# A two-layer graph and expert network: neighbour mean over product rows, expert rows loaded at once, last norm on ScalarE, first expert gather behind shared turns

**Profiler page.** One profiled execution on the slowest core, in us unless ns is written; L12 is line 12 of the kernel. 1 busy time (PEld: TensorE's weight loads), 2 busy tenths in 40 slices (PEclk: granted clock), 3 DMA queues, 4 the chain that ended last, 5 costly groups with the idle time before them and its releaser, 6 DMA issues.

```text
span 2974.1 us, 39670 instructions
## 1 busy us (share of the span) xinstructions
PE 2128.1 (72%) x10562; PEld 1702.2 (57%) x10562; DVE 1742.6 (59%) x4161; ACT 1108.1 (37%) x2947; POOL 2006.1 (67%) x1998
## 2 busy tenths in 40 slices
PE   4367768775777777778999999806555555749990
PEld 3245545554555555567889999804343333739980
DVE  7678988884777778883422222255554444564337
ACT  1486556653566666633233333220000000213333
POOL 2777767775777777777767777447777777027655
PEclk9588877777777777878999999958998877769995
DMA  5455455533555555324211111166333334312225
GB/s 135 123 134 131 127 127 134 135 96 96 131 135 135 133 135 136 90 61 142 85 56 39 38 37 39 55 209 201 103 103 103 103 103 97 101 54 72 71 64 171
DMA packets 211595, 315.02 MB, mean 106 GB/s; under 512 B 65825, under 2 KB 157044, under 8 KB 211092
## 3 DMA queue, kind: packets, MB, share of 16 engines
q0 software_dynamic: 84048, 198.89, 24.8%
q1 hardware_dynamic: 126342, 113.20, 12.8%
q10 hardware_dynamic: 990, 0.41, 0.1%
HBM read 276.44 MB, written 36.29 MB: 105 GB/s over the span
## 4 chain that ended last, share of the span: by engine, by line
PE 34%; POOL 10%; DVE 5%; issue 4%; DMA 4%; ACT 1%; SPq 0%; DVEq 0%; POOLq 0%
PE bank L1798 11%; PE bank L1915 10%; POOL arena L2194 10%; PE bank L1866 3%; PE bank L1879 3%; PE bank L2252 3%; DMA arena<-norm_table,arena 2%; PE bank L1826 1%; PE bank L1901 1%; PE bank L2219 1%; DMA arena<-pair_rows 1%; PE bank L1818 1%; DVE x_nodes L2425 0%; DVE ln_stats L2273 0%; DMA norm_table<-arena 0%
## 5 line engine op out<-in xcount | busy, mean ns | idle before, releaser
L685 POOL DMA_INDIRECT arena<-table,arena x830 | 806.4, 972 | 332.8 <-issue 233.4
L823 PE MATMUL bank<-arena 128*128 128x264 f32 x1660 | 609.1, 514 | 188.2 <-DVE arena L1062 122.2
L823 PEld LDWEIGHTS bank<-arena 128*128 128x128 f32 x1660 | 382.3, 249 | 299.9 <-DVE arena L1037 87.6
L1341 POOL DMA_INDIRECT sorted_places<-edge_value,edge_place x391 | 418.9, 1071 | 119.2 <-issue 119.2
L2194 POOL DMA_INDIRECT arena<-norm_table,arena x415 | 405.5, 977 | 138.1 <-issue 118.2
L2252 PE MATMUL bank<-arena 128*128 128x258 f32 x830 | 270.1, 481 | 184.9 <-DMA arena<-norm_table,arena 179.6
L1721 ACT ACTIVATE arena<-bank,arena 128x128 f32<-128x128 f32 x704 | 201.3, 369 | 380.1 <-PE bank L1798 380.1
L1798 PE MATMUL bank<-arena 128*128 128x128 f32 x2816 | 337.4, 276 | 0.2 <-DVE arena L2122 0.2
L2252 PEld LDWEIGHTS bank<-arena 128*128 128x128 f32 x830 | 186.6, 235 | 261.6 <-DMA arena<-norm_table,arena 221.2
L2347 DVE TENSOR_TENSOR arena<-arena,bank 128x258 f32 x415 | 175.9, 424 | 273.4 <-PE bank L2252 242.4
L1062 DVE TENSOR_TENSOR arena<-arena,bank 128x264 f32 x830 | 313.5, 423 | 31.6 <-PE bank L823 27.6
(11 more groups left out here) (320 smaller groups left out, 3114.2 us busy)
## 6 DMA issues: line engine op xcount, KB each, us to landing
arena<-local_rows SPq DMA_DIRECT2D x206, 128.0 KB
arena<-in_L_ffn_w SPq DMA_DIRECT2D x32, 512.0 KB, 10.2
arena<-table,arena POOLq DMA_INDIRECT x830
arena<-pair_rows SPq DMA_DIRECT2D x48, 256.0 KB, 4.4
arena<-in_L_ffn_W1p SPq DMA_DIRECT2D x8, 1024.0 KB, 12.1
arena<-in_L_ffn_W2p SPq DMA_DIRECT2D x8, 1024.0 KB, 12.4
arena<-norm_table,arena POOLq DMA_INDIRECT x415
table<-arena SPq DMA_DIRECT2D x48, 132.0 KB, 2.0
```

What stands on the lines that cost most here:

```text
L685: g_.indirect_dma_start(out=ring[:, c % (RING * G), :], out_offset=None, in_=tables[layer], in_offset=bass.IndirectOffsetOnAxis(ap=item_sr ...
L823: p.matmul(bank[SUM_BANKS[i % 4]][:, 0:ROW], sum_hot[:, (g % 3) * G + k, :], ring[:, i % (RING * G), :], start=True, stop=True).then_inc(s ...
L1341: g.indirect_dma_start(out=sorted_places, out_offset=bass.IndirectOffsetOnAxis(ap=edge_at[0:n, c:c + 1], axis=0), in_=edge_value[0:n, c:c ...
```

**Old kernel.**

| what | value |
|---|---|
| median of 3 runs | 2977.61 us (2972.95 to 2982.35) |
| profiled execution, own time | 2975.39 us |
| its span | 2974.1 us |
| busy PE / PEld | 2128.1 / 1702.2 us |
| busy DVE / ACT / POOL | 1742.6 / 1108.1 / 2006.1 us |
| granted TensorE clock, mean | 0.83 of full speed |
| DMA | 315.02 MB, mean 106 GB/s |

**Reference program.**

```python
def _L1_gnn_ref(x, W1, b1, W2, b2, edge_index):      # x is layernorm(x)
    dst, nbr = edge_index[0], edge_index[1]          # edge_index = [src, dst]
    agg = segment_sum(x[nbr], dst, num_segments=n)
    cnt = segment_sum(ones, dst, num_segments=n)
    mean = agg / maximum(cnt, 1.0)[:, None]
    return x @ W1.T + b1 + mean @ W2.T + b2

def _L1_ffn_ref(x, ...):                             # x is layernorm(x)
    topk_vals, topk_idx = top_k(x @ gate_w + gate_b, 2)
    topk_w = softmax(topk_vals)
    h = relu(einsum('bsh,ehf->bsef', x, w1) + b1)
    expert_out = einsum('bsef,efh->bseh', h, w2) + b2
    moe = sum(topk_w[..., None] * take(expert_out, topk_idx))
    y = x + moe
    return (y - mean(y)) / sqrt(var(y) + 1e-5) * gamma + beta
```

**Modification.**

- The neighbour mean is taken over rows that are already multiplied by `W2`: each normed row is turned, multiplied and evicted to `t_rows`, and these go to `norm_table`. After the sums, one VectorE operation multiplies a tile's sum by the reciprocal count and adds it to `x`. The statistics and norms for the second router go by four groups of tiles (`NODES`), the rows of one group between the operations of the next.
- `picked` has a buffer for each of the 25 tiles, so the loads of expert rows wait for no buffer; so has `y` in the last block, and its first 8 loads are issued ahead of the pairs. Outputs are stored behind all loads.
- The last norm's subtract and scale is one ScalarE operation per tile, with a bias `shift` that VectorE computes by group.
- The first expert gather of the first expert block waits for the last turn of the shared expert's rows in place of the last add of its output.
- The loads of the mean's biases stand behind the pair loads, and the turned weights are copied between groups 1 and 0 of the norm.

```diff
+    def token_rows_vector(v, layer, n):
...
+        v.wait_ge(root_ready, (LN_FIRST, LN_GRAPH)[layer] + n + 1)
...
-        m.picked = arena.take(PICKS, 2, D)
-        m.y = arena.take(YS, D)
+        m.picked = arena.take(NT, 2, D)
+        if layer == 1:
+            arena.used = 0
+            m.y = arena.take(NT, D)
...
     def pairs_sync(q, layer, j):
-        if j >= PICKS:
-            q.wait_ge(pair_added, layer * NT + j - PICKS + 1)
-        q.dma_start(m.picked[0:n, j % PICKS, :, :], rows[j, 0:n, :, :]).then_inc(picked_landed[j % PICKS], 16)
+        q.dma_start(m.picked[0:n, j, :, :], rows[j, 0:n, :, :]).then_inc(picked_landed[j // 2], 16)
...
     def experts_gpsimd(g, layer):
         if layer == 0:
-            g.wait_ge(x_shared, NT)
+            g.wait_ge(shared_turned, 2 * NT)
...
     def experts_scalar(a, layer):
         if layer == 1:
-            ln_root(a, LN_GRAPH)
-            tokens_scalar(a, 1, range(NT))
+            for n, nodes in enumerate(NODES):
+                part = rstd[:, nodes[0]:nodes[-1] + 1]
+                a.wait_ge(var_ready, LN_GRAPH + n + 1)
+                a.activation(part, part, ACT.Sqrt).then_inc(root_ready, 1)
+                tokens_scalar(a, 1, nodes)
...
     def pairs_scalar(a, layer):
+        for n in range(NGR + 2):
+            rows = table_scalar(a, GROUPS[n - 2]) if layer == 0 and n >= 2 else iter(())
+            for j in GROUPS[n] if n < NGR else ():
                 wait_picked(a, layer, j)
+                pair = m.picked[:, j, :, :]
                 for k in range(2):
+                    o = a.activation(pair[:, k, :], pair[:, k, :], ACT.Copy, scale=m.pair_w[:, k, j:j + 1])
                 o.then_inc(pair_scaled, 1)
+                next(rows, None)
+            if 1 <= n <= NGR:
+                part = rstd[:, GROUPS[n - 1][0]:GROUPS[n - 1][-1] + 1]
+                a.wait_ge(var_ready, first + n)
                 a.activation(part, part, ACT.Sqrt).then_inc(root_ready, 1)
+            for _ in rows:
+                pass
+            if layer == 1 and n >= 2:
+                last_scalar(a, n - 2)
+
+    def last_scalar(a, n):
+        a.wait_ge(shift_ready, shift_ready_from + n + 1)
+        for j in GROUPS[n]:
+            y = spaces[1].y[:, j, :]
+            a.activation(y, y, ACT.Identity, bias=shift[:, j:j + 1], scale=rstd[:, j:j + 1]).then_inc(scaled_in, 1)
...
     def experts_vector(v, layer):
         else:
-            ln_stats(v, LN_GRAPH, lambda j: v.wait_ge(x_graph, x_graph_value[j]))
-            v.wait_ge(x_graph, 3 * NT)
-            for i in range(NT):
...
-                ln_row(v, m.tok[:, i % 4, :], i).then_inc(token_row, 1)
+            rows = iter(())
+            for n in range(NNG):
+                mean_nodes_vector(v, n, rows)
+                rows = token_rows_vector(v, 1, n)
+            for _ in rows:
+                pass
...
     def mean_sync(q):
+        for j in range(NT):
+            pairs_sync(q, 0, j)
         for n, name in ((0, "L1_gnn_b1"), (1, "L1_gnn_b2")):
-            q.dma_start(b12[:, n, :], dr[name].partition_broadcast(P)).then_inc(mean_w_landed, 16)
-        for i in range(NT + 2 * PICKS):
...
+            q.dma_start(b12[:, n, :], dr[name].partition_broadcast(P)).then_inc(mean_b_landed, 16)
+        for j in range(NT):
+            n = rows_of(j)
+            q.wait_ge(table_kept, j + 1)
+            q.dma_start(norm_table[j * P:j * P + n, :], t_rows[0:n, j % 4, :]).then_inc(norm_landed[j % 4], 16)
...
+    def mean_turned_scalar(a, j):
+        a.wait_ge(turned_psum, 2 * (j + 1))
+        if j >= 2:
+            a.wait_ge(own_psum, j - 1)
+        a.activation(n_T[:, j % 2, :], bank[j % 2][:, 0:K * P], ACT.Copy).then_inc(turned_T, 1)
+
+    def table_scalar(a, nodes):
+        for j in range(nodes[0], nodes[-1] + 2):
+            if j <= nodes[-1]:
+                mean_turned_scalar(a, j)
+            if j > nodes[0]:
+                i = j - 1
+                a.wait_ge(own_psum, i + 1)
+                if i >= 4:
+                    wait_table_written(a, i - 4)
+                a.activation(t_rows[:, i % 4, :], bank[2 + i % 2][:, 0:D], ACT.Copy).then_inc(table_kept, 1)
+            yield
...
     def mean_tensor(p):
...
         p.wait_ge(wT_ready, 2)
+        for j in range(NT + 1):
+            if j < NT:
+                p.wait_ge(norm_row, j + 1)
+                turn_mean_tensor(p, j, n_rows[:, j % 4, :])
+            if j:
+                product_tensor(p, j - 1)
...
-        for i in range(NT + 2):
-            if 1 <= i <= NT:
-                p.wait_ge(mean_row, i)
-                turn_mean_tensor(p, NT + i - 1, means[:, (i - 1) % 4, :])
-            if i >= 2:
-                product_tensor(p, NT + i - 2)
...
     def mean_vector(v):
         for n in range(NGR + 1):
             if n < NGR:
                 group_stats(v, 0, n, lambda j: x[:, j, :])
+            if n == 1:
+                mean_weights_vector(v)
             if n:
                 group_root(v, 0, n - 1)
                 for j in GROUPS[n - 1]:
+                    if j >= 4:
+                        v.wait_ge(turned_psum, 2 * (j - 3))
+                    ln_row(v, n_rows[:, j % 4, :], j).then_inc(norm_row, 1)
...
+    def mean_nodes_vector(v, n, rows):
+        nodes = NODES[n]
+        for j in nodes:
+            v.wait_ge(x_graph, 2 * j + 2)
+            v.scalar_tensor_tensor(x[:, j, :], sums[:, j, 0:D], r_cnt[:, j:j + 1], x[:, j, :], ALU.mult,
+                                   ALU.add).then_inc(x_graph, 1)
+            if j > nodes[0]:
+                v.wait_ge(x_graph, x_graph_value[j - 1])
+                vo(v.bn_stats(stats[:, j - 1, :], x[:, j - 1, :]))
+                next(rows, None)
+                next(rows, None)
+        for _ in rows:
+            pass
...
+        group_variances(v, nodes)
...
     def last_sync(q):
         q.wait_ge(second_psum, qi(1, NTILES[1] - 1))
+        for j in range(NT + Y_AHEAD):
             if j < NT:
                 n = rows_of(j)
+                q.dma_start(m.y[0:n, j, :], token_rows[1][j * P:j * P + n, :]).then_inc(picked_landed[j // 2], 16)
+            if j >= Y_AHEAD:
+                pairs_sync(q, 1, j - Y_AHEAD)
+        for j in range(NT):
+            n = rows_of(j)
+            q.wait_ge(y_free, j + 1)
+            q.dma_start(out[j * P:j * P + n, :], x[0:n, j, :]).then_inc(out_landed, 16)
...
     def last_vector(v):
             if 1 <= n <= NGR:
                 group_root(v, 1, n - 1)
-                for j in GROUPS[n - 1]:
-                    y = m.y[:, j % YS, :]
-                    v.tensor_scalar(y, y, mean_var[:, j, 0:1], rstd[:, j:j + 1], ALU.subtract,
-                                    ALU.mult).then_inc(scaled_in, 1)
+                part = slice(GROUPS[n - 1][0], GROUPS[n - 1][-1] + 1)
+                v.scalar_tensor_tensor(shift[:, part], mean_var[:, part, 0], -1.0, rstd[:, part], ALU.mult,
+                                       ALU.mult).then_inc(shift_ready, 1)
```

More of the change, by code:

```diff
@@ L158, in build @@
     rstd = sbuf("ln_rstd", [P, NT])
+    shift = sbuf("ln_shift", [P, NT])
     item_tile_row = sbuf("item_tile_row", [1, NI], I32)
@@ L425, in build @@
     LN_GRAPH = LN_PICKS + NGR
-    LN_LAST = LN_GRAPH + 1
+    LN_LAST = LN_GRAPH + NNG
     def ln_stats(v, use, tile_ready):
@@ L994, in nodes_vector @@
         vo.wait()
-        part = slice(nodes[0], last + 1)
+        part = slice(nodes[0], nodes[-1] + 1)
         v.tensor_scalar(rstd[:, part], mean_var[:, part, 1], EPS, None, ALU.add).then_inc(var_ready, 1)
-    def token_rows_vector(v, n):
+    def token_rows_vector(v, layer, n):
         nodes = NODES[n]
         part = slice(nodes[0], nodes[-1] + 1)
-        v.wait_ge(root_ready, LN_FIRST + n + 1)
+        v.wait_ge(root_ready, (LN_FIRST, LN_GRAPH)[layer] + n + 1)
         vo(v.reciprocal(rstd[:, part], rstd[:, part]))
@@ L1006, in token_rows_vector @@
             if j >= 4:
-                v.wait_ge(token_turned, 2 * (j - 3))
-                v.wait_ge(token_landed[j % 4], 16 * slot_count(0, j - 4, 4))
-            ln_row(v, spaces[0].tok[:, j % 4, :], j).then_inc(token_row, 1)
+                v.wait_ge(token_turned, 2 * (layer * NT + j - 3))
+                v.wait_ge(token_landed[j % 4], 16 * slot_count(layer, j - 4, 4))
+            ln_row(v, spaces[layer].tok[:, j % 4, :], j).then_inc(token_row, 1)
             yield
-        if n == 0:
+        if layer == 0 and n == 0:
             for c in range(2):
@@ L1451, in build @@
     n_T = arena.take(2, K * P)
-    means = arena.take(4, D)
+    t_rows = arena.take(4, D)
     r_cnt = arena.take(NT)
@@ L1506, in build @@
     tout_ready = sem("expert_output_ready")
-    picked_landed, picked_landed_from = local_landed + x_landed, local_counts + [16, 16, 32]
+    picked_landed = local_landed + x_landed + table_landed + [stream_written]
+    picked_landed_from = local_counts + [16, 16, 32] + [table_value(1, max(range(i, NT, FB))) for i in range(FB)]
```

(62 more changed lines are left out.)

54 lines of the change are left out of this document (12 added, 42 removed).

**Effect.** Run time went down by 0.96%.

The changed kernel took 2951.18 us (median of 4 runs, 2948.21 to 2954.63) beside 2979.98 us of the kernel before: ratio 0.9904, 95% interval 0.9876 to 0.9931. In a later session it took 2952.24 us beside 2975.55, ratio 0.9918 (0.9900 to 0.9936). The profiled execution took 2954.63 us, with a span of 2953.3.

A forecast was written before the change was run, and what follows sets the result against it. The prediction took no engine to bound the whole kernel, but chains across engines around the change. Sum: 2977.6 - 31 + 6 - 4 - 11 = 2937.6 us, range 2920 to 2956.

The forecast's parts named there:

- The gather stretch between: Neighbour gathers, issued by GpSimd: count and size of gathers stay, so the stretch should keep its length.
- The product pass and the statistics leave the stage behind the sums: Last neighbour sum to second router's scores: 73 us becomes some 42, with scaled adds and grouped statistics; gain 31 us.
- The same product ahead of the gathers: Before the first neighbour gather: product over rows ends near 1992, first gather moves from 1990.2 to near 1996; cost 6 us.
- the strongest way to slower: Ahead of gathers: tile steps one after another, some 3 us; first gather 40 us late, kernel 2990 us; slower: 0.02.
- One help that the forecast named: Ahead of the gathers: loading all expert rows at once makes the scalings continuous, 3.50 us for 8.
- The first expert gather behind the last shared turn: First expert block: the gather starts before the last shared add, TensorE gets its tile about 4 us sooner.
- The closing norm: Last stage: less VectorE work, no buffer waits, GpSimd becomes the limit with bubbles between groups; gain 11 of 77 us.
- The forecast's two savings: Closing norm: 14.3 us leave VectorE for ScalarE, and loads no longer wait for buffers; gain 11 us for the stage.

**Why the prediction was right in sign and range, and where its sum missed.**

The forecast was 2937.6 us, 40 less than before, with 2920 to 2956 as its range. The kernel took 2951.2, in the range but 14 above the centre. The main cause of the gain is that the weight product and most of the norm's statistics left the stage between the last neighbour sum and the second router's scores: it fell from 72.4 to 43.3 us, for 8.1 us more ahead of the gathers. The gather stretch between kept its length, as forecast (542.6 and 543.2 us). Four terms:

**The product pass and the statistics leave the stage behind the sums: forecast 31 us, measured 29.1.** The mechanism was right: a scaled add per tile in place of the product, and statistics by groups while earlier groups go through the router. With the product ahead but the statistics taken over all tiles at once, the stage took 52.0 us, so leaving out the pass is 20.5 us of it, not the 31.7 that the pass lasted: the scaled adds that replace it take 10.0 us. The grouping, which runs statistics while TensorE works on the router's rows, is the other 8.6. What is left is mostly TensorE's pass over these rows: it starts 5.9 us behind the last sum (2547.84 us) where it started 42.4 us behind it (2575.15), and takes 37.4 us instead of 30.0, at a granted clock of 0.50 (1.2 GHz) in both. TensorE's first row of that pass, in the changed kernel and in the kernel before:

```profile
2547.84 1.12 PE L1840 MATMUL bank<-ident,arena 128*128 128x128 f32 x4 [6.49 <-DVE arena L447]
```

```profile
2575.15 1.12 PE L1818 MATMUL bank<-ident,arena 128*128 128x128 f32 x4 [11.75 <-DVE arena L446]
```

**The same product ahead of the gathers: forecast +6, measured +8.1 (68.0 to 76.1 us).** The net was near, and so was the path: a start near 1946 us behind two groups of tiles, and 1.27 to 1.7 us a tile, against 1948.8 us and 1.8 us measured. That each tile would take some 3 us, the strongest way to slower, did not come. One help that the forecast named was none: the loads of expert rows at once. With these loads held back by six buffers and the product in place, the stage took 74.5 us, so they were worth nothing there. Without the product they matter: with the product put back behind the sums and all loads at once, ahead of the stores to the table, the stage took 57.9 us, against 68.0 before. The product's full price in this place is thus 18.1 us, against 20.5 that its removal gave behind the sums. The move alone is nearly even: with the statistics over all tiles in both, the kernel took 2968.98 us with the product behind the sums and 2966.6 with it ahead. The grouping on top of it is what gains. Whether the statistics could have been grouped with the product left behind the sums was not run. What sets the stage ahead of the gathers is a late start and then a chain: TensorE gets its first row 26 us behind the last expert product, since VectorE takes two groups' statistics first, and then works 44 us (1948.8 to 1992.9) on 25 tiles, handing each to ScalarE and back. Its own waits there were short behind that start; the first gather follows 6 us later, behind the last eviction and store. These lines of the waits of the changed kernel from 1948 to 1994 us show it (us in total, times, longest us; the 19.4 is the wait ahead of the first row):

```profile
PE bank L2250 <- DVE arena L447: 22.3, 4, 19.4
PE bank L2260 <- ACT arena L2226: 5.6, 7, 1.3
```

**The first expert gather behind the last shared turn: forecast 4 us, measured 3.9.** TensorE's first expert product now starts 2.1 us behind the last shared add instead of 6.0, since the gathered tile is already there.

**The closing norm: forecast 11 us, measured 0.8 (78.6 to 77.8), and 1.4 in a second trace.** This is the step that failed, and it is 10 of the 14 us. The forecast counted 14.3 us of VectorE work and waits for buffers as if they lay on the path, and made GpSimd's summed work the new limit, with some bubbles. GpSimd was not that limit: in the changed kernel it waited 18.7 us for gamma's input. The stage runs round a ring: gamma of group n on GpSimd, then in GpSimd's order the pair adds of group n+2, then VectorE's adds and statistics of n+2, and only behind these, in VectorE's order, the scale (or shift) of group n+1, which gamma of n+1 waits for. The first round, from gamma to gamma, takes 11.3 us where VectorE scales and 11.4 where ScalarE does. Two runs show the ring. With subtract and scale back on VectorE the closing stage took 77.3 us, the same. With all work as in the changed kernel and only gamma put one group later in GpSimd's order it took 65.9 us, 11.9 less, and the kernel 0.9880 of the time before (0.9843 to 0.9917); GpSimd's wait for gamma's input fell from 18.7 to 2.9 us. The ring was there before the change: the same waits stand in this part of GpSimd's timeline of the kernel before, where VectorE's scale (L2419) ends them and rounds take 11.3 and 14.4 us (L2387 is gamma, L1670 the pair adds):

```profile
2921.08 4.44 POOL L2387 TENSOR_TENSOR arena<-arena,gamma_beta 128x256 f32<-128x256 f32 x6 [2.98 <-DVE arena L2419]
2925.48 3.99 POOL L1670 TENSOR_TENSOR arena<-arena 128x256 f32<-128x256 f32 x5
2932.38 4.61 POOL L2387 TENSOR_TENSOR arena<-arena,gamma_beta 128x256 f32<-128x256 f32 x6 [2.91 <-DVE arena L2419]
...
2946.77 3.88 POOL L2387 TENSOR_TENSOR arena<-arena,gamma_beta 128x256 f32<-128x256 f32 x5 [2.43 <-DVE arena L2419]
```

The second of these rounds is 3 us longer, and a late load of pairs stands in it, for which ScalarE waited 7.35 us. The forecast's two savings were not nothing, but a later start took them back:

| closing stage, us | last product to first gamma | first gamma to the end | together |
|---|---|---|---|
| before | 25.6 | 53.0 | 78.6 |
| changed | 31.1 | 46.7 | 77.8 |
| changed, subtract and scale back on VectorE | 26.7 | 50.6 | 77.3 |
| changed, gamma one group later | 30.2 | 35.7 | 65.9 |

Behind the first gamma, having the loads early goes with 2.4 us less (53.0 to 50.6), and moving the scale to ScalarE gave 3.9 (50.6 to 46.7). But ScalarE takes up its first scale only behind the pair scalings of the third group, so that the first gamma comes 5.5 us later than before. In the changed kernel the first group's shift (L2451) was ready at 2902.0 us, and its scale (L1773) began at 2905.9:

```profile
2901.86 0.17 DVE L2451 SCALAR_TENSOR_TENSOR ln_shift<-ln_mean_var,ln_rstd 128x6 f32<-128x6 f32 x1
2905.94 3.04 ACT L1773 ACTIVATE arena<-arena,ln_shift,ln_rstd 128x256 f32<-128x256 f32 x6
```

The Trainium skill, in "Perfetto Trace Analysis", section "Optimizing Scalar/DVE Operations", says that moving work from VectorE to ScalarE may make sense if VectorE is saturated. The traces agree by contrast: VectorE was busy for 55.1 of the 78.6 us of the closing stage before, and moving 14.3 us off it bought nothing net.

What stays open is how far the changed kernel is ahead of the one with the product put back: 7.6 us by one trace each, from the last shared add to the end, 12 to 16 us by the ratios. The sign is the same in both.

**What to carry to other kernels.**

In a stage that runs by groups over several engines in fixed order, write the round as a ring before crediting any engine's busy time: which operation of group n waits for which of n+1 only because it stands behind it in one engine's order. Changing that order gained 11.9 us here, where moving 14.3 us of work to an idler engine gained none on balance. And a pass that moves to an earlier stage has to be priced together with the other changes there: the early loads gave 10 us without the moved product and nothing with it, so the two terms may not be added up one by one.

**What the runs showed of the hardware.**

VectorE's add of 128x256 floats from two SBUF operands took 425 ns where GpSimd only issued gathers (the adds of the shared expert's output), but 649 ns on average in the closing stage of the changed kernel, and 733 with the gaps of GpSimd closed; GpSimd's own multiplications by gamma went from 828 to 872 ns. Groups by line over 2896 us to the end, of the changed kernel and then of the one with gamma later:

```profile
L2457 DVE TENSOR_TENSOR x_nodes<-x_nodes,arena 128x256 f32<-128x256 f32 x25 | 14.6, 649 | 0.0
```

```profile
L2425 POOL TENSOR_TENSOR arena<-arena,gamma_beta 128x256 f32<-128x256 f32 x25 | 21.0, 872 | 2.9 <-ACT arena L1774 2.9
L2458 DVE TENSOR_TENSOR x_nodes<-x_nodes,arena 128x256 f32<-128x256 f32 x25 | 16.7, 733 | 0.0
```

The Trainium skill, in "GPSIMD Engine Reference", section "1. Specifications", names the SBUF interfaces as shared between the two engines, with contention where VectorE has two SBUF inputs. The times above agree. In the closing stage no run took the sharing away by itself. It did not undo the gain of closing the gaps.

Ahead of the gathers one VectorE operation is seen with GpSimd at work and without. A subtraction of a constant from 128x415 floats took 5.42 us in the changed kernel, where it began while GpSimd was filling a 128x6450 buffer, and ended 0.3 us behind the fill; in the kernel before it came after the fill and took 0.37 us. All eight traces agree: 5.35 to 5.48 us in the six with the overlap, 0.37 in the two without. An add of two SBUF operands did not stretch in the same company (0.43 us, L2289). GpSimd's fill and VectorE's operations, in the changed kernel and then in the kernel before:

```profile
1924.83 5.49 POOL L1663 MEMSET arena<- 128x6450 f32 x1
1925.20 5.42 DVE L2329 TENSOR_SCALAR arena<-arena 128x415 f32<-128x415 f32 x1 [1.60 <-DMA arena<-sorted_places]
```

```profile
1924.40 5.49 POOL L1655 MEMSET arena<- 128x6450 f32 x1
1928.77 0.43 DVE L2289 TENSOR_TENSOR arena<-arena 128x256 f32<-128x256 f32 x1 [5.61 <-DMA arena<-in_L_gnn_b]
1931.40 0.37 DVE L2295 TENSOR_SCALAR arena<-arena 128x415 f32<-128x415 f32 x1
```
